# Computing the last unit of a three-layer graph network graph by graph, in pieces of 256 columns

### What does this kernel compute?

```python
# x (32, 256, 256), adj (32, 256, 256); L = 3 layers, D = 256, hidden width 4 * D = 1024
for l in range(3):
    scores = si[:, :, None] + sj[:, None, :] + attn_b[l]      # leaky ReLU, masked
    attn = softmax(scores)
    agg = einsum('bij,bjd->bid', attn, x)
    h = layernorm(x + agg, g1[l], beta1[l])
    ff = gelu(h @ W1[l] + b1[l], approximate=False) @ W2[l] + b2[l]
    x = layernorm(h + ff, g2[l], beta2[l])
out = _layernorm(x_in + x)                                    # x_in: the input x; no scale or shift
```

### What does the change do?

The last unit (u = U - 1) leaves the common loop on TensorE, ScalarE and VectorE. Its first product is made in 16 pieces of 256 columns, k = 0 to 7 for graph 0 and 8 to 15 for graph 1; GELU, both halves and the second product follow these pieces. The three bank and buffer rings stay, and `graph_project` still runs three pieces behind. On VectorE the order of the previous unit's remaining work among the pieces is written anew: `add_ff(U - 2)` now stands behind the third piece (before: behind the first), and the norm of graph 0 stands among the pieces of graph 1. On GpSimd a few items swap places.

```diff
+            def graph_hidden(g, c):
+                w, q = U - 1, FC * (U - 1) + g * FC + c
...
+                pe.wait_ge(s_glo, q - NB1 + 1)
+                parts = [(a, b, k) for k in range(KD) for a, b in ((w1_hi, nt_hi), (w1_hi, nt_lo), (w1_lo, nt_hi))]
+                for i, (a, b, k) in enumerate(parts):
+                    mm = pe.matmul(f1_bank[q % NB1][:, 0:R * P].rearrange("p (t n) -> p t n", t=R),
+                                   a[:, L - 1, k, c * P:(c + 1) * P], b[w % 2][:, g * R:(g + 1) * R, k, :],
+                                   start=(i == 0), stop=(i == len(parts) - 1))
+                mm.then_inc(s_f1, 1)
+
+            def graph_project(g, c):
+                q = FC * (U - 1) + g * FC + c
+                pe.wait_ge(s_glo, q + 1)
+                if q == FC * (U - 1):
+                    pe.wait_ge(s_z, U - 1)
+                for r in range(R):
+                    for i, (a, b) in enumerate(((g_hi, w2_hi), (g_hi, w2_lo), (g_lo, w2_hi))):
+                        mm = pe.matmul(f2_bank[:, g * R + r, :], a[q % 3][:, r * P:(r + 1) * P], b[:, L - 1, c, :],
...
+                mm.then_inc(s_f2 if c < FC - 1 else s_half, 1)
...
-            for u in range(8, U):
+            for u in range(8, U - 1):
...
-            project(U - 1, 5)
-            for g in range(G):
-                for c in (FC - 2, FC - 1):
...
+            for k in range(3):
+                graph_hidden(0, k)
+                project(U - 2, FC - 3 + k)
+            for k in range(3, G * FC):
+                graph_hidden(k // FC, k % FC)
+                graph_project((k - 3) // FC, (k - 3) % FC)
+            for k in range(G * FC - 3, G * FC):
+                graph_project(k // FC, k % FC)
...
+            def graph_gelu(k):
+                q = FC * (U - 1) + k
+                act.wait_ge(s_f1, q + 1)
+                act.activation(f1_bank[q % NB1][:, 0:R * P], f1_bank[q % NB1][:, 0:R * P], ACT.Gelu,
+                               bias=b1_col[:, L - 1, k % FC:k % FC + 1]).then_inc(s_gelu, 1)
+
+            def graph_g_high(k):
+                q = FC * (U - 1) + k
+                act.wait_ge(s_gelu, q + 1)
+                if k == FC + 2:
+                    act.wait_ge(s_half, 1)
+                else:
+                    act.wait_ge(s_f2, q - 2 if k < FC + 2 else q - 3)
+                act.activation(g_hi[q % 3][:, 0:R * P], f1_bank[q % NB1][:, 0:R * P], ACT.Identity).then_inc(s_ghi, 1)
...
+            graph_gelu(0)
+            graph_gelu(1)
+            graph_g_high(0)
+            graph_g_high(1)
+            final_norm(U - 3)
+            for k in range(2, G * FC):
+                graph_gelu(k)
+                graph_g_high(k)
             final_norm(U - 2)
...
+            def graph_gl(k):
+                q = FC * w + k
+                dve.wait_ge(s_ghi, q + 1)
+                dve.tensor_tensor(g_lo[q % 3][:, 0:R * P], f1_bank[q % NB1][:, 0:R * P], g_hi[q % 3][:, 0:R * P],
+                                  ALU.subtract).then_inc(s_glo, 1)
...
+            graph_gl(0)
+            graph_gl(1)
+            graph_gl(2)
+            add_ff(U - 2)
+            graph_gl(3)
+            layer_norm2_stats(U - 2)
+            graph_gl(4)
+            graph_gl(5)
+            graph_gl(6)
+            normalise2(U - 2)
+            graph_gl(7)
+            graph_gl(8)
+            graph_gl(9)
             last_sum(0)
+            graph_gl(10)
+            graph_gl(11)
+            last_centre(0)
+            graph_gl(12)
+            final_stats(U - 2)
+            graph_gl(13)
+            last_scale(0)
+            graph_gl(14)
+            graph_gl(15)
+            last_stats(0)
             last_sum(1)
-            last_centre(0)
-            last_scale(0)
             last_centre(1)
             last_scale(1)
+            last_stats(1)
             last_normalise(1)
...
             skip_shift(U - 1)
+            rstd(1, U - 2)
             row_beside_x0(U - 2)
-            rstd(1, U - 2)
             new_x_scale(U - 2)
             last_final_sum(U - 2)
+            last_rstd(1, 0, s_mvt, s_vet, s_rst)
             row_beside_x0(U - 1)
             rstd(2, U - 2 - LAST0)
-            for g in range(G):
-                last_rstd(1, g, s_mvt, s_vet, s_rst)
+            last_rstd(1, 1, s_mvt, s_vet, s_rst)
             last_bias(0)
```

More of the change, by code:

```diff
@@ L506, in project @@
                 mm.then_inc(s_f2, 1)
+            def graph_hidden(g, c):
+                w, q = U - 1, FC * (U - 1) + g * FC + c
+                if q == FC * w:
+                    pe.wait_ge(s_nthi, 16 * (w + 1))
+                    pe.wait_ge(s_ntlo, 16 * (w + 1))
+                pe.wait_ge(s_glo, q - NB1 + 1)
[13 more added lines that the diff above has]
+                        mm = pe.matmul(f2_bank[:, g * R + r, :], a[q % 3][:, r * P:(r + 1) * P], b[:, L - 1, c, :],
+                                       start=(c == 0 and i == 0 and r == 0), stop=(c == FC - 1 and i == 2),
+                                       skip_group_check=True)
+                mm.then_inc(s_f2 if c < FC - 1 else s_half, 1)
             def columns():
@@ L1485, in iteration @@
                     layer_norm1_stats(u + 2)
-                if fin_ and u < U - 1:
+                if fin_:
                     final_stats(u - 1)
                 gl(u, 7)
-                if u == U - 1:
-                    final_stats(u - 1)
                 if exp_:
@@ L1537, in last_scale, with last_stats @@
                                              ALU.mult, ALU.add).then_inc(s_ot, 1)
+            def last_stats(g):
                 for t in range(g * R, (g + 1) * R):
@@ L1753, in _ @@
             skip_shift(U - 1)
+            row_beside_x0(U - 2)
             rstd(1, U - 2)
-            row_beside_x0(U - 2)
             new_x_scale(U - 2)
             last_final_sum(U - 2)
+            last_rstd(1, 0, s_mvt, s_vet, s_rst)
             row_beside_x0(U - 1)
             rstd(2, U - 2 - LAST0)
-            for g in range(G):
-                last_rstd(1, g, s_mvt, s_vet, s_rst)
+            last_rstd(1, 1, s_mvt, s_vet, s_rst)
             last_bias(0)
```

### What does the profiler show before the change?

The page is one execution under the profiler, slowest core; times in us unless marked ns, Lnnn a source line. Parts: engine busy times, 40 slices in busy tenths (PEclk is TensorE's granted clock), DMA queues, the critical chain, the costliest instruction groups (busy, mean ns, idle before and its releaser), DMA issues.

```text
span 1203.8 us, 25139 instructions
## 1 busy us (share of the span) xinstructions
PE 1174.2 (98%) x8353; PEld 831.1 (69%) x8353; DVE 1008.0 (84%) x3328; ACT 1016.8 (84%) x1844; POOL 858.0 (71%) x880
## 2 busy tenths in 40 slices
PE   5999999999999999999999999999999999999995
PEld 4776777767777776776677677777676777676664
DVE  7899989998887888788788778887888888887656
ACT  4799998788888888888888888888999999999663
POOL 1646586886766676667666766676788989987877
PEclk9799999999999999999999999999999999999998
DMA  7976445244222223333223223323343455443422
GB/s 254 235 190 154 84 124 140 49 111 93 58 54 54 53 62 54 53 57 61 58 50 60 61 55 50 64 56 65 75 99 88 100 112 97 88 106 97 100 68 71
DMA packets 248749, 107.16 MB, mean 89 GB/s; under 512 B 204936, under 2 KB 240812, under 8 KB 248620
## 3 DMA queue, kind: packets, MB, share of 16 engines
q1 hardware_dynamic: 248620, 105.57, 39.1%
HBM read 42.62 MB, written 12.58 MB: 46 GB/s over the span
## 4 chain that ended last, share of the span: by engine, by line
PE 85%; DVE 6%; ACT 3%; POOL 2%; issue 2%; DMA 1%; SPq 1%; DVEq 0%; POOLq 0%; ACTq 0%
PE f_bank L503 37%; PE f_bank L491 37%; PE xb L478 10%; PE s_bank L464 1%; POOL x_store L1584 1%; DVE bs L1160 1%; DVE junk L1079 1%; DVE g_lo L1181 1%; DMA stage<-in_adj 1%; DVE mask L1090 1%; DMA nrm<-in_L_gnn_b 1%; DVE x_store L1192 1%; ACT g_hi L794 0%; ACT e L752 0%; DVE nrm L1151 0%
## 5 line engine op out<-in xcount | busy, mean ns | idle before, releaser
L503 PE MATMUL f_bank<-w_hi,g_hi 128*128 128x256 bf16 x1528 | 416.5, 273 | 0.7 <-DVE x_store L1187 0.2
L503 PE MATMUL f_bank<-w_hi,g_lo 128*128 128x256 bf16 x1528 | 416.5, 273 | 0.0
L503 PE MATMUL f_bank<-w_lo,g_hi 128*128 128x256 bf16 x1528 | 416.5, 273 | 0.0
L1181 DVE TENSOR_TENSOR g_lo<-f_bank,g_hi 128x512 bf16<-128x512 f32 x384 | 261.3, 682 | 87.5 <-ACT g_hi L794 86.6
L786 ACT ACTIVATE f_bank<-f_bank,cols 128x512 f32<-128x512 f32 x384 | 252.4, 657 | 89.6 <-PE f_bank L491 88.8
L491 PE MATMUL f_bank<-nt_hi,w_hi 128*128 128x512 f16 x768 | 291.4, 379 | 1.0 <-DVE g_lo L1181 0.7
L491 PE MATMUL f_bank<-nt_lo,w_hi 128*128 128x512 f16 x768 | 291.2, 379 | 0.0
L491 PE MATMUL f_bank<-nt_hi,w_lo 128*128 128x512 f16 x768 | 291.1, 379 | 0.0
L794 ACT ACTIVATE g_hi<-f_bank 128x512 bf16<-128x512 f32 x384 | 226.6, 593 | 53.1 <-PE f_bank L503 50.3
L1584 POOL TENSOR_TENSOR x_store<-x_store,g_row 128x512 f32<-128x512 f32 x94 | 154.0, 1659 | 118.0 <-DVE x_store L1192 118.0
L503 PEld LDWEIGHTS f_bank<-w_hi,g_hi 128*128 128x128 bf16 x1528 | 149.4, 98 | 55.8 <-issue 3.0
(11 more groups left out here) (86 smaller groups left out, 2037.5 us busy)
## 6 DMA issues: line engine op xcount, KB each, us to landing
x_store<-in_x SPq DMA_DIRECT2D x16, 512.0 KB, 4.9
stage<-in_adj SPq DMA_DIRECT2D x16, 512.0 KB, 4.8
mask<-mask_store SPq DMA_DIRECT2D x32, 256.0 KB, 2.8
stage<-in_x SPq DMA_DIRECT2D x16, 512.0 KB, 3.9
out<-stage SPq DMA_DIRECT2D x15, 512.0 KB, 3.2
x_store<-in_L_gnn_W SPq DMA_DIRECT2D x6, 1024.0 KB, 7.3
mask_store<-mask SPq DMA_DIRECT2D x16, 256.0 KB, 2.9
pt_hi<-p_hi SPq DMA_TRANSPOSE x48, 3.1
```

The costliest lines, as they stand in the source:

```text
L503: mm = pe.matmul(f2_bank[:, t, :], a[q % 3][:, t * P:(t + 1) * P], b[:, l, c, :], start=(c == 0 and i == 0 and t % 2 == 0), stop=(c == FC ...
L1181: dve.tensor_tensor(g_lo[q % 3][:], f1_bank[q % NB1][:], g_hi[q % 3][:], ALU.subtract)\
```

### What were the times without the change?

| what | value |
|---|---|
| time, median of 3 | 1207.38 us |
| profiled execution: time, span | 1205.9 us, 1203.8 us |
| busy over the span: PE, DVE, ACT, POOL | 98%, 84%, 84%, 71% |
| chain that ended last, PE's share | 85% |
| PE busy from 1171.20 to 1191.00 us | 19.68 of 19.80 us, granted clock 1.00 |
| PE busy from 1191.00 to 1203.80 us | 0.17 of 12.80 us, mean granted clock 0.59 |
| DVE, ACT busy from 1171.20 to 1191.00 us | 12.34, 9.74 us |

### What happened to the run time?

Run time stayed within half a per cent, up by 0.2%.

The changed kernel takes 1208.71 us (median of 18 runs, 1207.32 to 1211.03); the kernel before, run beside it, 1206.18 us (18 runs, 1205.35 to 1207.42). The ratio is 1.002, 95% interval 1.0014 to 1.0026: slower by 2.5 us, with 0.2% inside the interval. The profiled execution took 1209.35 us with a span of 1207.2 us.

A forecast was written before the change was run, and what follows sets the result against it. The prediction took TensorE to bound the last unit: ending 5.3 us later, with a tail 3.1 us shorter, 2.2 us net, plus 0.8 for the clock. 1207.4 + 3.0 gave 1210.4 us, range 1207.2 to 1213.2.

The forecast's parts named there:

- The release: Last unit, TensorE: norm until about 1174.66 us, three half-size operations 1.2 us, add 1.23; first projection at about 1177.1 us.
- The work behind the release: Last unit, TensorE: 16 projections of 0.66 and 12 first products of 0.65 us remain, 18.4 us, ending near 1195.5.
- The clock: TensorE idles over 3 us before the first projection; half speed afterwards costs an estimated 0 to 2.5 us, taken as 0.8.
- The wait on GpSimd: Last unit: graph 0's scaling waits on GpSimd and holds back piece 14's low half; 1.0 us added, TensorE ending at 1196.5.
- The tail: Behind TensorE's end in the last unit: graph 0's centring to statistics leaves the path, 12.6 us becomes 9.5, 3.1 less.
- The sum: Whole kernel: TensorE ends 5.3 us later, less 3.1 behind it, 2.2 slower; plus 0.8 for half speed, 3.0 in all.
- The most likely outcome: Whole kernel: slower by over 0.2%, chance 0.60; within 0.2% had 0.30, faster by over 0.2% had 0.10.
- what would speak against it: Last unit: first projection about 2.4 us earlier, later waits hidden; TensorE ends near 1193, time about 1206 us, not slower.

### Why was the prediction right?

The change makes the kernel 2.5 us slower (1208.71 against 1206.18 us) because the last unit's first projection is released 1.9 us later, at a point at which TensorE has 2.7 us less of its work done, and because TensorE runs at half clock for 3.4 us right after that wait, which costs 1.7 us. TensorE ends 6.2 us later for it, and the tail behind it, the work from TensorE's end to the end of the program, is only 3.3 us shorter. The release hangs on VectorE's add of the previous unit, which the change put behind the low half of the third piece; that low half needs ScalarE, which is in an older unit's final norm until 1175.2 us. With the add alone put back behind the first low half the kernel took 1206.01 us; with ScalarE's norm alone moved behind the third piece, 1206.06 us. Both keep the 256-column pieces and are level with the kernel before. With matmuls that fill TensorE's wait, and the release as late as in the changed kernel, it took 1207.43 us.

Point by point:

- **The release.** The prediction put the first projection at about 1177.1 us by the clock of the trace before: norm until 1174.66, three half-length operations of an estimated 1.2 us, an add of 1.23. The trace after has 1177.72. An operation ahead of the change, VectorE's low half of the previous unit's last piece, lies 0.50 us later in it (1170.94 against 1170.44), so that is 1177.2 by the clock before. The norm that holds ScalarE is that of unit U - 3, not of the previous unit as the prediction has it; its time was read rightly. The three operations took 0.42, 0.38 and 0.42 us. The Trainium skill ("ScalarE: Activation LUTs", section "What ACT_TABLE_LOAD costs") gives an activation a fixed part and 0.83 ns for each further column; the trace agrees in the slope, GELU with a median of 0.662 us for 512 columns and 0.448 for 256, or 0.84 ns a column. That is why a half-length hand-over costs more than half.
- **The work behind the release.** The prediction counted 18.4 us of projections and first products from the release on. With the wait filled and the clock kept at 1.00 TensorE took 18.50 us from the first projection to its end. Before the change it was 15.81. Four first products stand ahead of the release in both kernels, and half-length ones do 0.65 us less work each, so 2.7 us more stand behind it. In TensorE's waits the same loss reads: 1.5 us for the previous unit's last low half (0.2 before) and 3.3 us for the add (none before). The prediction names only the second of these waits; its count of the work holds both.
- **The clock.** The prediction took 0.8 us, from an estimate of 0 to 2.5 that no row narrowed; measured 1.67, the 20.17 us from the first projection to TensorE's end less the 18.50 with the wait filled. TensorE did nothing for 3.3 us at a granted clock of 1.00, and the next 3.6 us ran at a mean of 0.52, nearly all of them at 1.2 GHz instead of 2.4. The Trainium skill ("TensorE: Matmul & The Clock Gate", section "HAM oscillation — how this bites in real kernels") describes a matmul kernel whose waits for data let the clock fall, so that each next burst starts slow; this trace shows one such slow burst, though the granted clock fell only behind the burst's first matmul.
- **The wait on GpSimd.** The prediction added 1.0 us because graph 0's scaling, which needs GpSimd, would hold back piece 14's low half. In the changed kernel TensorE has no gap after 1181.3 us, so this term was 0; it was 0 too with the wait filled, where TensorE ended within 0.3 us of the predicted 1195.5 by the clock before. In the changed kernel the low half ended at 1196.29, just ahead of its use near 1196.4. The term was mis-sized. What the traces offer as the reason, and no run tested alone, is that VectorE's normalisation of the previous unit, which GpSimd's chain follows, took 1.37 us, not 2.35 as before the change. Where the add was put back and TensorE came earlier, the wait did appear, with 1.1 us.
- **The tail.** Predicted 9.5 us instead of 12.6; measured 9.31 instead of 12.64, because graph 0's norm is done between the pieces of graph 1. The reciprocal root holds VectorE for 0.20 us there, where the prediction estimated 0.4.
- **The sum.** By the traces: later release 1.87, more work behind it 2.69, half clock 1.67: TensorE ends 6.23 us later (predicted 5.3 + 0.8). The tail is 3.33 shorter. That leaves 2.90 in the traces and 2.5 by the medians, predicted 3.0. So the path was right, and the closeness of the sum is partly luck: two terms were off, the clock by +0.9 and the GpSimd wait by -1.0, and cancelled. The most likely outcome, slower by over 0.2%, is borne out by the median alone, since the interval of 1.0014 to 1.0026 holds 0.2%. The forecast of 1210.4 us was built on 1207.38 us, a median of three runs; the 18 runs of the same kernel, which include those three, gave 1206.18, which is most of the difference to 1208.71.

The prediction said what would speak against it: a first projection about 2.4 us earlier, with the later waits hidden, would give about 1206 us. With the add alone put back the first projection came 2.5 us earlier than in the changed kernel, and the time was 1206.01 us, although a later wait of 1.1 us showed.

The rival to this account was that narrow pieces cost by themselves. They don't in matmul time (0.65 us against 1.30 for a piece of twice the length). But with the add alone put back the kernel was no faster than before either: TensorE ended 3.3 us later than before, mostly through waits of 1.2 us for the previous unit's last low half, 0.8 us for the add and 1.1 us for piece 14, and the shorter tail gives back just as much. What the change's other moves, such as the swapped items on GpSimd, are worth was not tried alone.

Putting the previous unit's add and statistics late in the kernel before, with its pieces of 512 columns, cost 7.0 us (1213.21 us), more than the 2.6 to 4.3 expected: the statistics had moved by 6.8 us, and the last unit's norm, behind GpSimd's work on them, started 5.8 us late. The price of a line moved down an engine's order is that of everything that hangs on it, not of the first wait alone.

### What carries over to other kernels?

When the last step is cut into smaller pieces so that its tail can start early, check what releases the next stage: the pieces ahead of the release become shorter, the release does not come earlier, and what they no longer cover is idle time. Keep an operation that frees an accumulator ahead of everything in its engine's order that waits for a third engine; here its place was worth 2.7 us. And price an idle TensorE with the clock it may lose: here 1.67 of 6.23 us came after the wait was over.

### What did the runs show of the hardware that was not expected?

The same normalisation on VectorE, four operations of 256 columns in float32, took 1.37 us after the change, 2.35 before it and 3.28 in the kernel with pieces of 512 columns and VectorE's add and statistics put late. Shape, type and operands are the same in all three. Single durations in the trace before and in that of the late statistics (line, engine, operation, count: duration in ns min/median/max, first and last start):

```profile
L1192 DVE TENSOR_SCALAR x_store<-x_store,mv,rs x4: 401/417/1352, 1180.0 to 1181.9; 128x256 f32<-128x256 f32 x4
```

```profile
L1192 DVE TENSOR_SCALAR x_store<-x_store,mv,rs x4: 400/877/1359, 1186.1 to 1188.9; 128x256 f32<-128x256 f32 x4
```

One operation of four took 1.35 us instead of 0.41 before the change, and with the late statistics two of four took 1.35 and 1.36. In both, GpSimd was in its addition of a row to the stage tile:

```profile
1178.97 2.54 POOL L1584 TENSOR_TENSOR stage<-stage,beta_row 128x512 f32<-128x512 f32 x2
```

```profile
1185.99 2.55 POOL L1592 TENSOR_TENSOR stage<-stage,beta_row 128x512 f32<-128x512 f32 x2
```

One such addition of half a tile takes about 1.27 us, close to the long duration. After the change GpSimd stood idle while VectorE normalised (1184.99 to 1186.36, GpSimd's next operation at 1186.44), and all four took 0.41. Behind that, by the traces, stands the swap on GpSimd (the two `row_beside_x0(U - 2)` and `rstd(1, U - 2)` lines, which the diff prints the wrong way round). Before the change this addition stands behind the reciprocal root (`rstd`) that the normalisation waits for, so the two run side by side; after it, ahead of the root, and the normalisation took 1.37 or 1.38 us in all four kernels with this order:

```profile
1178.11 2.49 POOL L1658 TENSOR_TENSOR stage<-stage,beta_row 128x512 f32<-128x512 f32 x2
...
1182.21 1.02 POOL L1647 TENSOR_TENSOR rs<-ve,mhalf_c 128x4 f32<-128x4 f32 x1
```

Not every VectorE instruction is slowed so: the four statistics of 256 columns took 1.40 us before the change, at 1175.71 us and beside a GpSimd addition (1175.19 to 1177.68), and 1.40 us with the late statistics, while GpSimd stood idle. The Trainium skill ("GPSIMD Engine Reference", section "1. Specifications") says that GpSimd shares its SBUF interfaces with VectorE and contends with some of its instructions; these traces agree, 1.35 us beside an addition against 0.41 without one, and no run here tried which instructions it concerns.

The clock also held through other waits: it stayed at 1.00 behind 2.7 us without work in the kernel with 512-column pieces and the late add, and behind 1.6 us with ScalarE's norm moved, while the changed kernel's 3.3 us were followed by 0.52. Each was seen in one trace.
